# Norm and transposes of a site's input in pieces, under the first tiles and inside the 16-head attention; loads and feed-forward seams reordered

### What does this kernel compute?

```python
def _L0_attn_ref(x, qkv_w, qkv_b, out_w, out_b, decay_alpha):   # 16 heads of 8, B, T, D = 8, 256, 128
    qkv = (x @ qkv_w.T + qkv_b).reshape(B, T, 3, NHEAD, HEAD_DIM).transpose(2, 0, 3, 1, 4)
    q, k, v = (qkv[0], qkv[1], qkv[2])
    logits = jnp.einsum('bhqd,bhkd->bhqk', q, k) / SCALE
    dist = jnp.abs(pos[None, :] - pos[:, None])
    logits = logits - jax.nn.softplus(decay_alpha)[:, None, None] * dist[None]
    attn = jax.nn.softmax(logits, axis=-1)
    out = jnp.einsum('bhqk,bhkd->bhqd', attn, v)
    return out.transpose(0, 2, 1, 3).reshape(B, T, D) @ out_w.T + out_b

def _layer(x, wqkv, qs, ksc, wo, lg, lb, w1, b1, w2, b2):   # of _L0_ffn_ref, run twice; 8 heads of 64
    h = shift_token(x)
    q, k, v = (to_heads(t) for t in jnp.split(h @ wqkv, 3, axis=-1))
    q, k = rotary_xpos(l2norm(q) * qs, l2norm(k) * ksc)
    x = x + local_attention(q, k, v).transpose(0, 2, 1, 3).reshape(b, n, INNER) @ wo
    h = shift_token(x)
    h = (h - h.mean(-1, keepdims=True)) / jnp.sqrt(h.var(-1, keepdims=True) + 1e-05) * lg + lb
    a, g = jnp.split(h @ w1 + b1, 2, axis=-1)
    return x + (a * jax.nn.gelu(g, approximate=False)) @ w2 + b2
...

x = L0_attn_x                                               # (8, 256, 128)
x = x + 0.5 * _L0_ffn_ref(_layernorm(x), ...)               # site 0: two layers
x = x + _L0_attn_ref(_layernorm(x), ...)                    # the 16-head attention
x = x + 0.5 * _L0_ffn_ref(_layernorm(x), ...)               # site 1: the same two layers
x = x + 0.5 * _L1_ffn_ref(_layernorm(x), ...)               # mixture of 12 experts
x = x + _L1_attn_ref(_layernorm(x), ...)
x = x + 0.5 * _L1_ffn_ref(_layernorm(x), ...)
```

### Which lines change?

The phases `tr` and `setup2` are gone. Their work is cut in pieces: at the first site four chunks of four tiles, placed between the first projections, rotary products and transposes of tile 0 to 2; at the second site eight batches of two tiles, each placed inside the 16-head attention two batches behind the one whose output it adds, and the last one beside tile 0. The attention itself is no phase of its own any more: the site's first projections stand between its last steps, and its two sets of PSUM banks are exchanged. x is loaded in four chunks, the first layer's projection weights, rotary tables and scales ahead of everything else, the second layer's and the output and feed-forward weights behind the vectors. At the feed-forward's seams some steps change places, the Gelu table's load on ScalarE among them, and the three steps that make softplus of the decay are spread out.

```diff
-        N_FIRST, N_VEC, N_ROWS, N_LATE = 7, 21, 6, 31
+        N_FIRST, N_VEC, N_LATE = 9, 26, 31
         def setup_sync(sp):
             def row(ap, n):
                 return ap.rearrange("(o n) -> o n", o=1).broadcast_to([P, n])
-            sp.dma_start(X[:, :, :], a["L0_attn_x"].rearrange("b (t p) d -> p (b t) d", p=P)).then_inc(s.ld_x, 16)
+            x_rows = a["L0_attn_x"].rearrange("b (t p) d -> p (b t) d", p=P)
+            def x_chunk(c, sem):
+                ts = slice(c * CT, (c + 1) * CT)
+                sp.dma_start(X[:, ts, :], x_rows[:, ts, :]).then_inc(sem, 16)
+            qkv = a["L0_ffn_wqkv"].rearrange("l k n -> k l n")
+            x_chunk(0, s.ld_x)
             sp.dma_start(ident[:, :], a["ident"]).then_inc(s.ld_x, 16)
+            x_chunk(1, s.ld_xr)
+            sp.dma_start(wqkv[:, 0, :], qkv[:, 0, :]).then_inc(s.ld_first, 16)
+            x_chunk(2, s.ld_xr)
+            x_chunk(3, s.ld_xr)
+            first = [(rot[:, :, :, :], a["rot"])]
+            qs, ks = a["L0_ffn_q_scale"], a["L0_ffn_k_scale"]
+            for t, src in ((ks_row, ks), (qs_row, qs)):
+                v = src.rearrange("(o l) d -> o l d", o=1)
+                first.append((t[:, :, 0, :], v.broadcast_to([P, DEPTH, LD])))
+                for h in range(2):
+                    first.append((t[:, :, 1, 32 * h:32 * h + 32],
+                                  v[:, :, 32 - 32 * h:64 - 32 * h].broadcast_to([P, DEPTH, 32])))
+            first.append((band[:, :, :], a["band"]))
...
+            vec_loads += [(wo[:, :, :, :], a["L0_ffn_wo"].rearrange("l (c k) n -> k l c n", k=P)),
+                          (wqkv[:, 1, :], qkv[:, 1, :]),
+                          (w2[:, 0, 0:2, :], a["L0_ffn_w2"][0, 0:256, :].rearrange("(c k) n -> k c n", k=P)),
+                          (w2[:, 1, 0:2, :], a["L0_ffn_w2"][1, 0:256, :].rearrange("(c k) n -> k c n", k=P)),
+                          (w2[0:HCH[2][1], :, 2, :], a["L0_ffn_w2"][:, 256:HID, :].rearrange("l k n -> k l n"))]
...
+        def vec_turned(pe):
+            pe.wait_ge(s.ld_vec, 16 * N_VEC)
+            pe.transpose(BO[:, 0:P], vec_rows[:, :], ident[:, :]).then_inc(s.vec_ps, 1)
+        TABLES = {"k0": 1, "q0": 2, "casts": 3, "vec": 4, "l1": 5, "aw": 6}
+        def rotary(dve, l, kinds):
+            for kind in kinds:
+                row_ = (qs_row, ks_row)[kind // 2][:, l, kind % 2, :]
+                m = dve.tensor_tensor(rtab[:, l, kind, :, :], rot[:, kind, :, :],
                                       bc(row_.unsqueeze(1), [P, 2, LD]), ALU.mult)
+            m.then_inc(s.wt_ready, 1)
+        def casts(dve):
+            dve.tensor_copy(ident_r[:, :], ident[:, :])
+            dve.tensor_copy(band_r[:, :, :], band[:, :, :]).then_inc(s.wt_ready, 1)
+        def vec_out(dve):
             dve.wait_ge(s.vec_ps, 1)
-            dve.tensor_copy(vec[:, :], B[0][:, 0:V_N]).then_inc(s.wt_ready, 1)
-            dve.wait_ge(s.wt_ready, 1)
+            dve.tensor_copy(vec[:, :], BO[:, 0:V_N]).then_inc(s.wt_ready, 1)
+            dve.wait_ge(s.wt_ready, TABLES["vec"])
             dve.tensor_scalar(vec[:, V_QKVB:V_QKVB + 1], vec[:, V_QKVB:V_QKVB + 1], AD ** -0.5, None, ALU.mult)
...
+        XE = (NCH, NBATCH)
+        XE_AT = (0, NCH + NBATCH)
+        XE_N = (0, NCH)
+        def xe_tiles(n, c):
+            w = NT // XE[n]
+            return range(c * w, (c + 1) * w)
+        def first_tokens(dve):
             dve.memset(uT[64:128, :].rearrange("p (b k) -> p b k", k=SEQ)[:, :, 0:1], 0.0)
...
+        def xe_moments(dve, n, c):
+            for t in xe_tiles(n, c):
+                m = dve.bn_stats(st6[:, t, :], X[:, t, :])
+            m.then_inc(s.stats_raw, 1)
+            dve.wait_ge(s.stats_raw, XE_N[n] + c + 1)
+            for t in xe_tiles(n, c):
+                m = dve.bn_aggr(mv[:, t, :], st6[:, t, :])
+            m.then_inc(s.stats_ready, 1)
+        def xe_normed(dve, n, c):
+            dve.wait_ge(s.rs_ready, XE_AT[n] + c + 1)
+            for t in xe_tiles(n, c):
+                m = dve.tensor_scalar(U[:, t, :], X[:, t, :], mv[:, t, 0:1], rs[:, 1, t:t + 1],
+                                      ALU.subtract, ALU.mult)
+            m.then_inc(s.ln_done, 1)
+        def xe_power(pool, n, c):
+            tiles = xe_tiles(n, c)
+            ts = slice(tiles[0], tiles[-1] + 1)
+            pool.wait_ge(s.stats_ready, XE_AT[n] + c + 1)
+            pool.tensor_scalar(rs[:, 0, ts], mv[:, ts, 1], LN_EPS, 0.0, ALU.add, ALU.add).then_inc(s.rs_var, 1)
+            pool.wait_ge(s.rs_var, XE_N[n] + c + 1)
+            pool.tensor_tensor(rs[:, 1, ts], rs[:, 0, ts], mhalf[:, 0:len(tiles)], ALU.pow).then_inc(s.rs_ready, 1)
+        def xe_turned(pe, n, c, bank):
+            pe.wait_ge(s.ln_done, XE_AT[n] + c + 1)
+            for j, t in enumerate(xe_tiles(n, c)):
+                m = pe.transpose(bank[:, j * P:(j + 1) * P], U[:, t, :], ident[:, :])
+            m.then_inc(s.ln_ps, 1)
+        def xe_out(act, n, c, bank):
+            w = NT * P // XE[n]
+            act.wait_ge(s.ln_ps, XE_N[n] + c + 1)
+            turned_out(act, uT[:, c * w:(c + 1) * w], bank[:, 0:w], True).then_inc(s.uT_ready, 1)
...
         def site_pe(pe, site, ph):
             lo0, ff0 = lo_pe(pe, 0, 2 * site), ff_pe(pe, 0, 2 * site)
             lo1, ff1 = lo_pe(pe, 1, 2 * site + 1), ff_pe(pe, 1, 2 * site + 1)
-            for q in range(-2, NT):
+            if not site:
+                pe.wait_ge(s.ld_x, 32)
+                xe_turned(pe, 0, 0, BO)
+                pe.wait_ge(s.ld_first, 16 * N_FIRST)
+                pe.wait_ge(s.uT_ready, 1)
+                lo0.step(-2)
+                xe_turned(pe, 0, 1, BP)
+                lo0.k_proj(1)
+                xe_turned(pe, 0, 2, BS[1])
+                lo0.q_proj(1)
+                lo0.q_turn(0)
+                xe_turned(pe, 0, 3, BS[0])
+                lo0.k_turn(0)
+                pe.wait_ge(s.uT_ready, NCH)
+                pe.wait_ge(s.wt_ready, TABLES["casts"])
+                lo0.step(0)
+                vec_turned(pe)
+            else:
+                aa = aa_pe(pe)
+                for n in range(NA + 1):
+                    aa.step(n)
+                lo0.k_proj(0)
+                lo0.q_proj(0)
+                aa.step(NA + 1)
+                aa.step(NA + 2)
+                lo0.k_proj(1)
+                aa.step(NA + 3)
+                lo0.q_proj(1)
+                lo0.q_turn(0)
+                lo0.k_turn(0)
+                lo0.step(0)
+                xe_turned(pe, 1, NBATCH - 1, BO)
+            for q in range(1, NT):
                 lo0.step(q)
             ff0(-1)
             lo0.step(NT)
             ff0(0)
             lo0.step(NT + 1)
-            for j in range(1, 6):
+            for j in range(1, 5):
                 ff0(j)
             lo1.k_proj(0)
             lo1.q_proj(0)
+            ff0(5)
             ff0(6)
+            lo1.k_proj(1)
             ff0(7)
-            lo1.k_proj(1)
+            lo1.q_turn(0)
+            lo1.q_proj(1)
             ff0(8)
-            lo1.q_proj(1)
-            lo1.q_turn(0)
+            lo1.k_turn(0)
             ff0(9)
-            lo1.k_turn(0)
             for q in range(NT):
                 lo1.step(q)
             ff1(-1)
...
                 ff1(j)
             phase_end(pe, "pe", ph)
+        ALPHA_AT = 6
         def site_dve(dve, site, ph):
             coef = COEF[1 + 2 * site]
             lo0, ff0 = lo_dve(dve, 0, 2 * site), ff_dve(dve, 0, 2 * site, coef)
             lo1, ff1 = lo_dve(dve, 1, 2 * site + 1), ff_dve(dve, 1, 2 * site + 1, coef)
-            for q in range(-2, NT - 1):
+            if not site:
+                first_tokens(dve)
+                dve.wait_ge(s.ld_x, 32)
+                xe_moments(dve, 0, 0)
+                dve.wait_ge(s.ld_xr, 48)
+                xe_moments(dve, 0, 1)
+                xe_normed(dve, 0, 0)
+                xe_moments(dve, 0, 2)
+                xe_normed(dve, 0, 1)
+                xe_moments(dve, 0, 3)
+                dve.wait_ge(s.ld_first, 16 * N_FIRST)
+                rotary(dve, 0, (2, 3))
+                dve.wait_ge(s.wt_ready, TABLES["k0"])
+                lo0.rope(0, 1)
+                xe_normed(dve, 0, 2)
+                rotary(dve, 0, (0, 1))
+                dve.wait_ge(s.wt_ready, TABLES["q0"])
+                lo0.rope(0, 0)
+                lo0.squares(0)
+                xe_normed(dve, 0, 3)
+                casts(dve)
+                lo0.rope(1, 1)
+                lo0.step(0)
+                vec_out(dve)
+                rotary(dve, 1, range(4))
+            else:
+                first_tokens(dve)
+                aa = aa_dve(dve)
+                for n in range(NA + 1):
+                    aa.step(n)
+                lo0.rope(0, 1)
+                aa.step(NA + 1)
+                lo0.rope(0, 0)
+                dve.wait_ge(s.a_norm, 2 * NBATCH)
+                lo0.squares(0)
+                aa.step(NA + 2)
+                aa.step(NA + 4)
```

(198 more changed lines are left out.)

123 lines of the change are left out of this document (30 added, 93 removed).

### What does the profiler show before the change?

One profiled execution on the slowest core, in us unless ns is written; L12 is line 12 of the kernel. 1 busy time (PEld: TensorE's weight loads), 2 busy tenths in 40 slices (PEclk: granted clock), 3 DMA queues, 4 the chain that ended last, 5 costly groups with the idle time before them and its releaser, 6 DMA issues. The chain is left out here.

```text
span 1461.0 us, 36545 instructions
## 1 busy us (share of the span) xinstructions
PE 1227.0 (84%) x12629; PEld 902.9 (62%) x12630; DVE 958.1 (66%) x2516; ACT 846.7 (58%) x2465; POOL 820.7 (56%) x856
## 2 busy tenths in 40 slices
PE   2899798999879989679998899989797839879783
PEld 1566585676755555336767566666497735659673
DVE  3899758998665656569985699957642345564224
ACT  2699847998434444359995599954343424234331
POOL 2899537997463442168982599933266630126662
PEclk9999999999989999879999999999799968779996
DMA  6001100011000000000110001121355530135554
GB/s 197 19 20 23 34 9 18 20 24 23 19 11 3 3 3 3 2 1 16 33 25 19 10 17 23 32 67 48 94 166 167 162 105 0 30 94 167 161 167 134
DMA packets 69967, 79.21 MB, mean 54 GB/s; under 512 B 26726, under 2 KB 49957, under 8 KB 69669
## 3 DMA queue, kind: packets, MB, share of 16 engines
q1 hardware_dynamic: 64165, 65.49, 16.0%
q0 software_dynamic: 5632, 11.55, 2.9%
HBM read 55.52 MB, written 8.91 MB: 44 GB/s over the span
## 5 line engine op out<-in xcount | busy, mean ns | idle before, releaser
L872 POOL TENSOR_TENSOR rnp<-ss,mhalf 128x16 f32<-128x16 f32 x64 | 186.4, 2912 | 22.8 <-DVE ss L722 22.3
L1945 DVE SCALAR_TENSOR_TENSOR act_b<-bank,vec,gl 128x128 f32<-128x128 f32 x264 | 76.8, 345 | 183.0 <-PE bank L1692 61.0
L1987 POOL DMA_INDIRECT arena<-u_rows,inv_u x88 | 87.2, 991 | 118.1 <-DVE inv_u L1916 42.6
L1768 ACT ACTIVATE gl<-bank,vec 128x128 f32<-128x128 f32 x264 | 78.0, 365 | 122.1 <-PE bank L1692 96.5
L1692 PE MATMUL bank<-arena 128*128 128x128 f32 x1056 | 144.2, 289 | 4.9 <-issue 2.3
L1692 PEld LDWEIGHTS bank<-arena 128*128 128x128 f32 x1056 | 134.3, 203 | 13.6 <-issue 7.9
L804 ACT ACTIVATE pA<-bank,nb,rn 128x128 f32<-128x128 f32 x256 | 113.3, 464 | 12.6 <-DVE nb L733 12.4
L804 ACT ACTIVATE pB<-bank,nb,rn 128x128 f32<-128x128 f32 x256 | 113.3, 462 | 9.4 <-DVE nb L733 9.3
L867 POOL TENSOR_TENSOR arena<-arena 128x512 f32<-128x512 f32 x64 | 105.2, 1643 | 9.1 <-DVE arena L697 9.1
L1492 DVE TENSOR_REDUCE act_b<-bank 128x2 f32<-128x512 f32 x128 | 79.5, 685 | 45.9 <-PE bank L1381 45.9
L1993 POOL DMA_INDIRECT y_rows<-stg,inv_u x88 | 87.3, 992 | 36.2 <-issue 23.8
(11 more groups left out here) (334 smaller groups left out, 3261.2 us busy)
## 6 DMA issues: line engine op xcount, KB each, us to landing
arena<-in_L_ffn_We SPq DMA_DIRECT2D x88, 384.0 KB
arena<-arena SPq DMA_DIRECT2D x64, 128.0 KB, 2.3
arena<-in_L_ffn_We SPq DMA_DIRECT2D x3, 768.0 KB, 7.4
arena<-U SPq DMA_DIRECT2D x32, 64.0 KB
u_rows<-U SPq DMA_DIRECT2D x2, 1024.0 KB, 5.3
U<-y_rows SPq DMA_DIRECT2D x8, 256.0 KB, 4.2
uT<-y_rows SPq DMA_DIRECT2D x8, 256.0 KB, 5.0
arena<-U SPq DMA_DIRECT2D x32, 63.5 KB
```

What stands on the lines that cost most here:

```text
L872: pool.tensor_tensor(rnp[:, :], ss[:, 1, :], mhalf[:, :], ALU.pow).then_inc(s.rn_self, 1)
L1987: pool.indirect_dma_start(xg[:, n % XG, :], None, u_rows[:, :], bass.IndirectOffsetOnAxis(ap=inv_u[:, 0, n:n + 1], axis=0))\
```

### What were the times without the change?

| | before |
|---|---|
| median of 3 runs | 1464.98 us (1462.84 to 1465.57) |
| time of the profiled execution | 1462.81 us |
| its span, first to last instruction | 1461.0 us |
| mean granted TensorE clock | 0.934 |
| busy: PE, DVE, ACT, POOL | 84%, 66%, 58%, 56% |
| chain that ended last: PE, DVE, issue, ACT | 24%, 9%, 4%, 3% |

### What was predicted before the run?

Both site starts were taken as bound by a chain of short steps at which all engines meet, not one full engine. 13 + 21 - 4 + 4 = 34 us saved, from 1464.98 to 1431 us, range 1419 to 1443.

### Did it help?

Change in run time: -3.3%.

The changed kernel takes 1415.18 us (median of 4 runs, 1412.83 to 1421.42) against 1465.28 us: a ratio of 0.967, 95% interval 0.9643 to 0.9697. By the ratio's interval the gain is 44 to 52 us; the changed kernel run again on another chip took 1413.80 us against 1460.49 there, 46.7 us less. The profiled executions differ by 45.8 us of span, 1461.0 to 1415.2, and the table places all of it. It gives the time between points that both timelines show: the start of the vector engine's residual add of tile 0, 13 and 15 (L740, after L720), the scalar engine's copy of the last normed feed-forward batch (L1069, after L1049), and the attention's output of a batch (L1516, after L1622).

A forecast was written before the change was run, and what follows sets the result against it.

The forecast's parts named there:

- The seams: Seams of the feed-forward stages, matmul engine 66% busy at clock 0.85: perhaps 1 us saved each, 4 us in all.
- its other three terms: Start of the first site 13 us saved, second site 21 us saved, 16-head attention 4 us given back.
- The start: First site: with fewer loads ahead, first scores come at about 33 us instead of 46.27, 13 us saved.
- The landmarks: First site: first projection at about 15 us instead of 30.78, first scores at about 33 us instead of 46.27.
- The second site: Tile 0's projections run beside the 16-head attention's tail; first scores at about 621 us instead of 641.89, 21 us saved.
- The attention: 16-head attention: 14 more transposes and some waits on a matmul engine 99% busy in a 10 us stretch, 4 us back.
- the norm's work into an idle vector engine: Inside the 16-head attention: norm pieces cost the vector engine about 2 us a batch, within its 30 to 40% idle time.
- The feared stall at each batch: Attention queues stall on the norm's GpSimd round, 5 us or more in seven batches; seam orders lose: 1470 us, slower 0.02.

### Why was the prediction right in direction and too small?

**The main cause.** The kernel became about 50 us faster (1465.28 to 1415.18; 46.7 us on another chip). About half of it, 25 us by the two timelines, lies in the feed-forward's seams, where attention tiles give way to feed-forward batches and these to the next layer's tiles. Most of it was lost before because ScalarE's queue held a table load, a normed copy and the first Gelus ahead of two copies that the matmul engine stood still for; with that order alone put back the kernel took 12.9 us longer. The new seam orders alone, put into the kernel before, saved 24.4 us by the medians (1461.84 to 1437.47, a ratio interval that stands for 19 to 25 us). The other half is the earlier start of each site: 9.4 us at the first and 18.9 at the second, less 5.2 us that the 16-head attention takes longer. That half is read from the timelines and agrees with the 22 to 24 us that the seam orders alone leave open. No run parted the earlier loads from the norm in pieces.

**The seams: 4 us forecast, 25 measured. This is the step that failed.** The prediction took 1 us for each seam from a window in which the matmul engine was 66% busy at a granted clock of 0.85, without asking what it waited for. The windows held the room: around the first seam the matmul engine was busy for only 9.84 of 16 us, at a granted clock of 0.82 and 0.75, and there are four such seams and two lead-ins to the next layer. The waits were ends of a chain through ScalarE. Gelu's table load of 1.28 us and the normed copy stood ahead of tile 14's copy, and the first Gelus ahead of tile 15's, and each copy held up a matmul queue with other work behind it. With ScalarE's order alone put back, the kernel took 12.9 us longer, and the four stretches from tile 13 to the last normed batch, which had gained 18.0 us, lost 16.3 of them. With only tile 15's copy put back behind the Gelus it took 5.1 us longer, 1.55 us at each seam. With the vector engine's order put back these stretches took 4.8 us longer; that wait seems to overlap with the one for tile 15's copy. At the first seam a part came from spreading out the softplus steps, one more table load of 1.28 us among them: the matmul engine had waited 3.28 us there and 1.65 at the other three. The lead-in to the next layer, started one batch earlier, gave the other 7.0 us, 1.3 of them because the clock happened to hold at one of the two; with the old lead-in put back the loss was 4.8 to 6.1 us, read from the stretches.

With 25 in place of 4 the prediction's sum gives 55 us. That is more than was measured, because its other three terms were together 7 us too high: 13, 21 and -4 forecast, 9.4, 18.9 and -5.2 measured. The two errors partly cancelled in the total.

A long step of that lead-in is GpSimd's power, 2.9 us, with a scaling behind it. In the kernel before, the second layer's first power at site 1 stands at

```profile
820.56 2.91 POOL L872 TENSOR_TENSOR rnp<-ss,mhalf 128x16 f32<-128x16 f32 x1
```

and in the changed kernel at

```profile
774.85 2.91 POOL L852 TENSOR_TENSOR rnp<-ss,mhalf 128x16 f32<-128x16 f32 x1
```

that is, the power starts 8.4 us after the last normed batch's copy (812.14) before and 4.4 us after it (770.43) now. Which engine's new order brings this no run took apart.

**The clock was part of the seams' price.** At the first seam the granted clock stood at 0.82 and 0.75 in the kernel before, between its two levels of 1.2 and 2.4 GHz, after a gap of 3.28 us in front of the output projection, and at 1.00 now. With ScalarE's order put back it fell again, to 0.86 and 0.71 at the second site's first seam; there the output projection, the products with the values and 12 up-projections took 2.08, 1.98 and 4.06 us instead of 1.09, 1.15 and 2.86, which is 3.0 us of the 5.3 that this seam lost. Over the four seams such matmuls lost 7.3 us of the 16.3, and in the kernel before 8.2 us of the 18.0. The fall does not follow from the wait alone: with the same 1.65 us wait at all four seams the clock held at 1.00 at one of them, which then lost only 2.3 us. Why it held there stays open. The Trainium skill (TensorE: Matmul & The Clock Gate, section "Part 1: The HAM clock gate") says that the engine's default state is throttled and that activity releases it. These windows agree, as the clock is low behind a wait and at 1.00 where work went on, but they don't tell when it falls.

**The start: 13 us forecast, 9.4 measured.** The landmarks were nearly right: first projection forecast at 15 us and seen at 16.68, where it still waited for the last of the early loads, and first scores at 33 and seen at 33.80. The saving was then counted there, at the scores, where it is 12.5 us. From the scores to tile 0's result the kernel before took 20.2 us and the changed one 23.3, and the prediction had no term for that. In the changed kernel the vector engine waits there 0.8 us for the vectors' transpose, works 1.2 us on the vectors and the second layer's tables, and waits 1.5 us instead of 0.6 for the first scores. That part was read from the two timelines only.

**The second site: 21 us forecast, 18.9 measured.** The forecast was that tile 0's projections run beside the attention's tail, and they do: the first projection stands 7.7 us ahead of the attention's last output instead of 15.1 behind it, and the first scores 8.9 us behind that output instead of 30.6, 21.7 us less. But the attention's last two batches, with these projections between their steps, now take 29.3 us instead of 25.0, which the forecast left out; from the scores to tile 0's result 1.5 us were won.

**The attention: 4 us back forecast, 5.2 measured,** and that in five batches of the eight, with the last two told above. The waits of the matmul engine in the five batches show it. Before:

```profile
PE bank L1403 <- DVE U L1516: 4.7, 5, 0.9
PE bank L1403 <- ACT hT L1560: 3.3, 3, 1.1
PE bank L1403 <- ACT hn L1560: 2.2, 2, 1.1
```

After (engine and line that waited, what for: us in total, times, longest):

```profile
PE bank L1505 <- ACT uT L500: 4.2, 4, 1.1
PE bank L1526 <- DVE arena L1605: 3.3, 5, 0.9
PE bank L1505 <- ACT hT L1679: 3.3, 3, 1.1
PE bank L1505 <- ACT hn L1679: 2.2, 2, 1.1
PE bank L1505 <- DVE U L1622: 0.9, 1, 0.9
PE bank L1505 <- ACT act_b L1671: 0.6, 3, 0.2
PE bank L1505 <- ACT gl L1671: 0.4, 2, 0.2
```

The waits grew from 10.2 to 14.9 us. The largest row is not the new cost: once a batch the scores wait for the bank that the site's transposes borrow (4.2 us), but this replaces a wait at the same line for the attention's output (4.7 us before, 0.9 now), and the two together grew by only 0.4. The new cost is that the transposed scores wait for a vector engine whose residual and moments stand ahead of the maximum's add (3.3 us), and 1.0 us of small waits for ScalarE. This is read from the waits; no run tested it. The prediction put the norm's work into an idle vector engine at 2 us a batch. It was 2.5 us, and the engine did have the room, idle for 41% of these batches before (28% in the 10 us stretch cited); but the matmul engine waited 3.3 us for it all the same, so room on average did not make the work free. The feared stall at each batch, 5 us or more, did not come: a batch grew from 21.4 to 22.5 us.

**The rest.** The expert stages were 3.1 us slower in the profile compared first and level with the kernel before when the same kernel was run again (461.4 us against 461.5); over eight profiles they ranged from 457.0 to 464.6 us. Part of the distance between 45.8 us by spans and 50 us by medians may be that.

### What carries over to other kernels?

Where two pipelines meet, list for each engine the order of its queue across the seam, and ask of every copy which matmul stands still for it: an operation that a full queue waits for goes ahead of table loads and of the next stage's work. Price a seam by the idle time of the bounding engine around it, and by the lowered clock as a second term that may or may not come (here 7 to 8 us of 16 to 18), times the number of seams, and follow the wait that ended last before you write a small number for it. Judge small changes by the stretches between fixed points of the timeline when another part of the kernel scatters more than the change is worth.

### What did the runs show of the hardware?

A switch of ScalarE's table cost 1.28 us here and nothing beside it: at the second site's first seam, in the kernel before, the copy ahead of the load ended at 774.19 us, the load took 774.21 to 775.49, and the next copy started at 775.50. The Trainium skill (ScalarE: Activation LUTs, section "What ACT_TABLE_LOAD costs") gives about 1283 ns for the load and about 1380 ns more for a drain; the first number agrees, the second is not seen at this place, and the measurement decides.

The same wait of 1.65 us ahead of an output projection brought the granted clock down at three of four seams (0.92 to 0.96 over the stretch) and left it at 1.00 at the fourth. The lead-in of the new order took 33.5 us at a clock of 1.00 and 34.8 us at 0.95. When the changed kernel was run again its stretches behind tile 13 repeated within 0.1 us and the attention's five batches too, while the expert stages ranged over 457.0 to 464.6 us in eight profiles.
